# GpSimd takes half of the low part of the probabilities in three of sixteen attention steps

## The edit

In steps 1, 5 and 6, GpSimd follows its high part of both key blocks (1024 columns) with the low part of the second key block (512 columns), and VectorE makes the low part of the first key block alone. A new semaphore, pt_shared, is waited for by TensorE ahead of that step's products and by ScalarE before it writes over that step's place in the ring. GpSimd waits for its own subtraction before it goes on.

```diff
+SHARED = (1, 5, 6)
...
+def shared_through(s):
+    return sum(step <= s for step in SHARED)
...
                 nc.gpsimd.tensor_scalar(pT[:, s % PRING, 0], expT[:, s % PRING], 1.0, 1.0, ALU.mult, ALU.mult).then_inc(pt_hi, 1)
+                if s in SHARED:
+                    pool.wait_ge(pt_hi, s + 1)
+                    nc.gpsimd.tensor_tensor(pT[:, s % PRING, 1, 1], expT[:, s % PRING, 1], pT[:, s % PRING, 0, 1],
+                                            ALU.subtract).then_inc(pt_shared, 1)
+                    pool.wait_ge(pt_shared, shared_through(s))
...
                     act.wait_ge(pt_lo, s - PRING + 1)
+                    if s - PRING in SHARED:
+                        act.wait_ge(pt_shared, shared_through(s - PRING))
...
                 pe.wait_ge(pt_lo, s + 1)
+                if s in SHARED:
+                    pe.wait_ge(pt_shared, shared_through(s))
...
                 dve.wait_ge(pt_hi, s + 1)
-                tt(pT[:, s % PRING, 1], expT[:, s % PRING], pT[:, s % PRING, 0], ALU.subtract).then_inc(pt_lo, 1)
+                part = slice(0, 1 if s in SHARED else 2)
+                tt(pT[:, s % PRING, 1, part], expT[:, s % PRING, part], pT[:, s % PRING, 0, part], ALU.subtract).then_inc(pt_lo, 1)
```

More of the change, by code:

```diff
@@ L213, in nonlocal_then_attention @@
         e2_mm, ex2, pt_hi, pt_lo = sem("e2_mm"), sem("ex2"), sem("pt_hi"), sem("pt_lo")
+        pt_shared = sem("pt_shared")
         pv_mm, o_hi, o_lo = sem("pv_mm"), sem("o_hi"), sem("o_lo")
```

## The computation

```python
# layer 0: non-local block without softmax, batch norm over the batch, residual
f   = einsum("bni,bim->bnm", theta_x, phi_x) / n
y   = einsum("bnm,bmi->bni", f, g_x)
wy  = einsum("ci,bihw->bchw", w_w, y) + w_b
x   = batchnorm(wy) * gamma + beta + x
# layer 1: attention of 4096 pixels over 1024 max-pooled keys
theta     = conv1x1(x, theta_w, theta_b)            # 32 channels
phi       = maxpool2(conv1x1(x, phi_w, phi_b))      # 32 channels
energy    = einsum("nid,ndj->nij", theta, phi)
attention = softmax(energy)
g         = maxpool2(conv1x1(x, g_w, g_b))          # 128 channels
out       = einsum("ncj,nij->nci", g, attention)
x         = gamma * conv1x1(out, out_w, out_b) + x
```

## Where the time went without the edit

| | |
|---|---|
| median of 3 runs | 187.57 us (187.42 to 188.15) |
| profiled execution | 187.91 us |
| its span, slowest core | 186.4 us (cores: 185.3 to 186.4) |
| TensorE busy | 173.7 us (93%) |
| VectorE busy | 134.6 us (72%) |
| ScalarE busy | 108.4 us (58%) |
| GpSimd busy | 32.4 us (17%) |
| GpSimd high parts, L397 | 16 in 22.0 us, mean 1373 ns |
| VectorE low parts, L1235 | 16 in 20.9 us, mean 1305 ns |

### Profiler output for the unedited kernel

One profiled execution on the slowest core, in us unless ns is written; L12 is line 12 of the kernel. 1 busy time (PEld: TensorE's weight loads), 2 busy tenths in 40 slices (PEclk: granted clock), 3 DMA queues, 4 the chain that ended last, 5 costly groups with the idle time before them and its releaser, 6 DMA issues.

```text
span 186.4 us, 2988 instructions; the slowest of 8 cores (185.3 to 186.4 us)
## 1 busy us (share of the span) xinstructions
PE 173.7 (93%) x1112; PEld 149.3 (80%) x1112; DVE 134.6 (72%) x228; ACT 108.4 (58%) x194; POOL 32.4 (17%) x59
## 2 busy tenths in 40 slices
PE   7689988999999989999999999997889999899991
PEld 2689988999999979998977757874568788688990
DVE  1277287466967699498627797998897999767462
ACT  4365454347727790592353587589998976645210
POOL 2000002000000000000020146000264642653400
PEclk9999999999999999999999999999999999999998
DMA  7799999999999997100000116000000001523413
GB/s 126 239 346 280 325 320 345 301 320 294 317 298 324 327 318 269 41 0 0 0 0 4 28 28 225 0 4 2 4 0 0 0 4 56 134 91 82 143 60 113
DMA packets 11518, 26.87 MB, mean 144 GB/s; under 512 B 1264, under 2 KB 2928, under 8 KB 11504
## 3 DMA queue, kind: packets, MB, share of 16 engines
q1 hardware_dynamic: 11504, 26.68, 45.4%
HBM read 24.32 MB, written 2.10 MB: 142 GB/s over the span
## 4 chain that ended last, share of the span: by engine, by line
PE 60%; DVE 19%; DMA 12%; issue 3%; ACT 2%; SPq 2%; DVEq 0%; ACTq 0%
PE psum L613 8%; DMA bgB<-in_bgB 8%; PE psum L615 8%; PE psum L614 8%; DVE nmax L1218 7%; PE psum L633 7%; PE psum L634 5%; PE psum L635 5%; DMA in_ring<-in_xT 4%; DVE pT L1235 3%; PE psum L878 3%; PE psum L636 3%; PE psum L665 2%; PE psum L670 2%; DVE xT L1079 2%
## 5 line engine op out<-in xcount | busy, mean ns | idle before, releaser
L633 PE MATMUL psum<-xT 128*128 128x258 f32 x128 | 44.1, 344 | 3.4 <-DVE xT L1079 1.8
L1079 DVE TENSOR_TENSOR xT<-in_ring,xT 128x1024 fp32r<-128x1024 f32 x29 | 35.1, 1222 | 14.0 <-ACT xT L454 14.0
L634 PE MATMUL psum<-xT 128*128 128x258 f32 x128 | 36.7, 286 | 0.0
L635 PE MATMUL psum<-xT 128*128 128x258 f32 x128 | 36.5, 285 | 0.0
L454 ACT CAST xT<-in_ring 128x1024 fp32r<-128x1024 f32 x29 | 30.2, 1054 | 9.6 <-DMA in_ring<-in_xT 9.5
L633 PEld LDWEIGHTS psum<-xT 128*128 128x128 f32 x128 | 24.7, 193 | 5.8 <-DVE xT L1079 2.5
L636 PE MATMUL psum<-xT 128*128 128x130 f32 x128 | 29.0, 226 | 0.0
L397 POOL TENSOR_SCALAR pT<-expT 128x1024 fp32r<-128x1024 f32 x16 | 22.0, 1373 | 38.3 <-ACT expT L553 37.3
L634 PEld LDWEIGHTS psum<-xT 128*128 128x128 f32 x128 | 24.9, 195 | 0.1
L1235 DVE TENSOR_TENSOR pT<-expT,pT 128x1024 fp32r<-128x1024 f32 x16 | 20.9, 1305 | 5.5 <-POOL pT L397 5.5
L635 PEld LDWEIGHTS psum<-xT 128*128 128x128 f32 x128 | 24.6, 192 | 0.0
(11 more groups left out here) (190 smaller groups left out, 329.8 us busy)
## 6 DMA issues: line engine op xcount, KB each, us to landing
in_ring<-in_xT SPq DMA_DIRECT2D x29, 512.0 KB, 12.9
xl<-in_x SPq DMA_DIRECT2D x8, 512.0 KB, 14.6
xadd<-in_x SPq DMA_DIRECT2D x4, 512.0 KB, 5.4
in_ring<-in_xT SPq DMA_DIRECT2D x6, 256.0 KB, 6.5
out_y<-ostage SPq DMA_DIRECT2D x6, 256.0 KB, 3.0
out_y<-ostage SPq DMA_DIRECT2D x4, 128.0 KB, 2.0
wgtT<-in_wgtT SPq DMA_DIRECT2D x1, 256.0 KB, 13.3
theta<-theta SPq DMA_DIRECT2D x4, 64.0 KB, 2.0
```

The lines of the kernel that those rows point to most:

```text
L633: nc.tensor.matmul(gram_bank(b, GRAM_C)[:, 0:SYMW], own[:, 0:P], own[:, 0:SYMW], start=first, stop=last)
L634: nc.tensor.matmul(gram_bank(b, GRAM_A)[:, 0:SYMW], low[:, 0:P], own[:, 0:SYMW], start=first, stop=False)
L635: nc.tensor.matmul(gram_bank(b, GRAM_B)[:, 0:SYMW], low[:, P:2 * P], own[:, 0:SYMW], start=first, stop=last)
L1079: tt(xT_lo(n), xt_in[:, n % XRING], xT_hi(n), ALU.subtract).then_inc(tr_lo, 1)
```

## Timing with the edit

Run time went up by 1.2%.

The kernel after the change takes 190.43 us (median of 4 runs, 189.66 to 190.89) against 187.86 us (187.42 to 188.24) for the kernel before in the same number of runs: ratio 1.0124, 95% interval 1.0093 to 1.0155, so slower by 2.3 us by the ratio and by 2.6 us between the medians. The forecast had the direction right and the size too small: 188.6 us was said, 1.0 us above the 187.57 us known then.

The account below looks back on a forecast made before the run. TensorE and VectorE were taken to run side by side without a rest; +0.9 and half of 1.05 (step 5), +0.3 (step 1), minus 0.6 gave about +1.1 us, so 188.6 us, range 187.0 to 190.2.

Parts of the forecast that it names:

- The main cause: Steps 1 and 5: GpSimd's new subtraction, estimated at 1.1 to 1.3 us, holds up VectorE's shift, for which TensorE waits.
- The cost of step 5: Step 5: shift some 0.9 us late for TensorE, plus half of 1.05 us for GpSimd's next copy.
- the next copy slipping in between VectorE's small instructions: Step 5: GpSimd's next copy may slip between VectorE's tiny operations, 1.05 us more, counted by half.
- The first part: Step 5: GpSimd's subtraction holds the shift until about 148.7 us, making TensorE some 0.9 us late.
- The cost of step 1: Step 1: same hold at 136.40 us, but TensorE comes only at 138.06; 0 to 1.1 us lost, counted as +0.3.
- The gain of 0.6 us: Steps 5 and 6: less VectorE work brings the output block forward; TensorE wins back at most its 0.62 us wait at 159.61.
- The sum: Whole kernel: +0.9 and half of 1.05 in step 5, +0.3 in step 1, minus 0.6, about +1.1 us.
- The third term: TensorE's wait for VectorE's output block at 159.61 us: at most 0.62 us won back, counted as minus 0.6.

## Afterwards

### Why the prediction was right in its direction and short in its size

**The main cause, as said: VectorE's shift is held up by GpSimd.** The prediction said that the two engines shut each other out, that GpSimd's new subtraction starts just before VectorE makes the next tile's shift (the amounts taken off its exponents, four columns) in steps 1 and 5, and that TensorE then waits for the shift. All three show in the trace after: VectorE's four-column subtraction takes 1.25 and 1.20 us instead of 0.15, and TensorE waits 0.68 us for the shift at 138.79 us and 1.30 us at 150.76 where it had no wait before. With GpSimd's subtractions put behind the shift, and all else as in the change, the kernel took 187.73 us (ratio to before 0.9968, 0.9929 to 1.0007) instead of 190.43. The stretch from TensorE's first transposes of a shift to VectorE's last output blocks took 54.0 us as in the kernel before, against 56.5 with the change. That run shows the cause: not the moved work of 3.9 us, not the added waits, but where two of the three subtractions fall. The third, in step 6, cost nothing (53.9 us in that stretch when it was moved alone).

The Trainium skill, SBUF — State Buffer, section "Who interferes with whom", says that a VectorE instruction with two SBUF inputs, or a copy in a 2-port mode, contends with a GpSimd instruction that reads SBUF, that issue order decides and that the loser blocks fully, while one with at most one SBUF input outside those modes does not contend. By that rule the trace agrees: the subtraction of two SBUF inputs (begun at 136.29 behind GpSimd's at 136.23) and the float32 copy of four columns (137.78 behind 137.61) lasted to the end of GpSimd's instruction, and the attention output's low part, from PSUM and SBUF, took its usual 0.68 us at 150.62 beside a GpSimd subtraction that began at 150.71 and took its usual 1.28. In which mode the copy ran, no trace shows.

**The cost of step 5: mis-sized.** The prediction put 0.9 us for the subtraction and half of 1.05 us for the next copy slipping in between VectorE's small instructions, 1.4 us in all. With the change in step 5 alone that stretch grew by 1.7 us (55.7 against 54.0), and the kernel took 189.62 us. The first part was right: 1.05 us of hold (1.20 against 0.15) less the 0.13 us of slack that the low part of the attention output had (ready at 148.82, wanted at 148.95). The second was counted by half, and it came in full: the copy slipped in on both occasions, and held VectorE's four-column copy for 0.72 us (0.90 or 0.89 against 0.17). The rows of the kernel before from which the slack in step 1 and in step 5 is read, the last of the shift and TensorE's transposes of it, then the low output:

```profile
136.87 0.16 DVE L1231 TENSOR_TENSOR shift<-shift,shift_r 128x4 f32<-128x4 f32 x1
...
138.06 0.60 PE L859 MATMUL psum<-ident,shift 128*2 128x128 f32 x4
...
148.14 0.68 DVE L1239 TENSOR_TENSOR ol<-psum,oh 128x512 fp32r<-128x512 f32 x1
```

**The cost of step 1: mis-sized for the same reason.** It was given 0.3 us within 0 to 1.1. TensorE comes for that shift 1.03 us after it used to be ready (138.06 against 136.87 + 0.16), which covers nearly all of the subtraction's hold of 1.10 us and none of the copy's 0.72. With step 1 alone the stretch grew by 0.9 us (54.9) and the kernel took 188.98 us. When the copies behind both subtractions were kept back until the shift was made, TensorE's wait in step 1 vanished, that in step 5 fell from 1.30 to 0.57 us, the stretch took 55.1 us and the kernel 189.0 us: of the 2.5 us, the next copy makes 1.4 and the subtraction itself 1.1.

**The gain of 0.6 us: this step failed.** The prediction let TensorE win back its wait of 0.62 us for an output block at 159.61 us. The wait did go, and 0.64 us came back at 163.46, in front of the next shift, now for ScalarE's exponentials. ScalarE's chain runs from the exponentials of step 9 over those of a block further ahead to the exponentials of step 10. In the kernel before these ended at 160.86, and TensorE began the transposes that need them at 161.08:

```profile
159.77 1.09 ACT L553 ACTIVATE expT<-psum 128x512 f32<-128x512 f32 x2
...
161.08 0.60 PE L859 MATMUL psum<-ident,shift 128*2 128x128 f32 x4
```

In the kernel with the half low parts left out TensorE followed 0.14 us behind ScalarE (161.11 to 161.25). By that it could have begun at 161.00 at the earliest: two chains ended within 0.1 us of each other, and only the one that ended last was visible. With the half low parts of steps 5 and 6 not made at all, VectorE had 1.1 us less to do, and the stretch fell by 0.1 us (53.9), the kernel taking 187.96 us at a ratio of 0.9981 (0.9956 to 1.0006). So that was the most that relieving VectorE there could bring, against the 0.6 us forecast.

**The sum.** Forecast: 1.4 + 0.3 - 0.6 = about +1.1 us. Measured in the stretch: +1.67 us with step 5 alone, the gain of at most 0.1 us already in it, +0.86 with step 1 alone, and +2.49 with all three. All three terms missed the same way. The median of 190.43 us lies 0.2 us above the stated range of 187.0 to 190.2, while the ratio on the 187.57 us known then (187.57 x 1.0124 = 189.9 us) lies within it. The mechanism of the loss was right. Its two terms were weighed by the chance of the second hold, for which the trace of before had half of the answer: GpSimd's next copies began there at 137.33 and 148.37, so their input would be there before a subtraction begun at 136.4 or 147.5 ended, 1.29 us later. That they get in between VectorE's small instructions, only the trace after shows. The third term was a wait that stood on two chains.

### What to carry to other kernels

Before moving work to GpSimd, look at what VectorE does in the time that it will take: not how busy VectorE is, but whether a short instruction with two SBUF inputs, or an SBUF-to-SBUF copy, stands there at the head of a chain that another engine waits for. It can be held until the GpSimd instruction ends, here 1.05 to 1.10 us longer for one of 0.15, and a chain of short dependent ones can be held again by the next, if that gets in at a gap: here 0.72 us more. One wait that starts GpSimd behind the chain took the whole loss away. And before counting a wait of the bounding engine as winnable, follow the second-last releaser too: here it ended within 0.1 us of the last.

### What had not been expected

- The second hold, that of VectorE's four-column copy by GpSimd's next copy, came every time: on all eight cores in both steps of the kernel after, and on all eight with the change in step 5 alone and in step 1 alone (0.89 to 0.90 us for a copy of 0.17). In the kernel after, GpSimd's subtraction ends at 137.52, VectorE's held one at 137.54, and VectorE's rounding starts at 137.58; GpSimd's next copy starts at 137.61, between that and VectorE's copy at 137.78.
- GpSimd's subtraction of 512 columns takes 1.28 to 1.29 us where VectorE does not hold it up, about as much as VectorE needs for 1024 (1.22 us). The Trainium skill, GPSIMD Engine Reference, section "Elementwise — side-by-side cycle accounting", puts a two-input operation at about 2.6 cycles an element of 1.2 GHz, which gives an estimate of 1.1 us for 512 without the start; the trace has (1.29 - 0.45) / 384 = 2.2 ns a column between the subtractions of 128 columns (0.45 us, on 32 partitions) and of 512 (on 128), the same rate, which leaves about 0.2 us of start.
- The attention stage repeats to within 0.13 us over the eight cores of a run, in all eight kernels profiled, while its start differs by up to 2.3 us (126.28 to 128.59 with the half low parts of steps 5 and 6 left out). Such a stretch told the +0.9 us of step 1 from the +1.7 us of step 5, where the ratios of whole times, 1.0067 and 1.0087, have intervals that overlap.
